# The tail of sublayer 5 (state-space sublayer of a twelve-sublayer network) as one program in halves of four token tiles

## Chip, cores and metric

The kernel runs on 1 core of one Trainium2 chip, as one program launched once. The metric is device time in microseconds (us) of one execution, the median over several runs. The input stays the same, 16 sequences of 64 tokens with 256 features, in float32.

## What is computed

Twelve sublayers (`L0_xattn` to `L3_ffn`) are added one after the other to a stream `x` of 1024 tokens x 256 features. The change lies in the fifth, `L1_attn`, and at the head of the sixth, `L1_ffn`. The fifth, cut to what matters here:

```python
n = layernorm(x)                         # plain, eps 1e-5
s = _ln(n, n1_g, n1_b)                   # second norm, feeds the scan; n itself is kept
y = selective_scan(silu(conv(s @ in_proj.T)))    # 256 channels, 16 states, 64 steps
y = (y + x_c * Dp) * silu(z)             # gating
h = y @ out_proj_w.T                     # output product
r = n + _ln(h, mnorm_g, mnorm_b)         # normalisation of the product
f = _ln(r, n2_g, n2_b)
r = r + leaky_relu(f @ ffn_w1.T) @ ffn_w2.T      # 256 -> 1024 -> 256, slope 0.01
x = x + (r + _ln(r, n3_g, n3_b) @ fe_w.T + fe_b)
```

The sixth sublayer begins with `layernorm(x)` and uses ternary weights (`round(W / mean|W|)` clipped to -1..1) that are prepared while the fifth runs.

## The kernel before

Tokens lie in eight tiles of 128 (tokens on the partitions): `x_tok` is the stream `x`, `xn_tok` a normalised copy, `sub_inner_stream` (`s` in the code) the inner stream `r`. Turned copies with features on the partitions are `xn_feat`, `sub_u` (scan output), `sub_z` (gate) and `sub_leaky_hidden` (8 chunks of 128 hidden features x 1024 tokens). `banks` is the PSUM memory, 8 banks of 512 float32. `weights` holds the weights of this sublayer and of the next.

Each engine (TensorE PE, VectorE DVE, ScalarE ACT, GpSimd POOL, SyncE SP) has its own list of instructions, and semaphores order them. A stage is one `nc.Block()`: all engines meet at its end. After most stages `k.clear()` lets SP set each semaphore that was used back to zero, one instruction each, and all engines meet again. In the sublayer's tail no engine starts a stage before all have ended the one ahead of it. There is no scheduler: the code's order is the engines' order.

From the end of the scans on, `layer4_attn` runs these stages one by one over all eight tiles:

1. gating `u * z` on VectorE (L2970);
2. `token_product` with `wout` (PE L2633), copied to `xn_tok` (DVE L2974);
3. `normalize` without turning: statistics L151, their aggregate L154, variance L156, square root on ScalarE L195, reciprocal L159, scaling L175;
4. times `mg`, plus `mb`, plus the inner stream (L2984, L2985);
5. `normalize` of the inner stream, turned by PE (L221) and brought back by ScalarE with scale and shift (L210);
6. `project`: 16 units of 512 tokens x 128 hidden features (PE L250), copied by ScalarE (L260), leaky by VectorE (L2991);
7. `token_product` with `w2` (PE L2633), added to the inner stream (L2994); beside it `TernaryIntegers` prepares the next sublayer's weights: sums of absolute values (ACT L2159), their total (PE L2164), scales (L2170 to L2172) and six passes of 128x2048 (L2175 to L2177) through `xn_tok`;
8. `normalize` of the inner stream, turned;
9. `token_product` with `fe`, then three additions a tile (L3000, L3002, L3003).

Then the next sublayer's `normalize` (stage 10) takes statistics of `x_tok` again, since 5 is not in `FRESH` (sublayers whose statistics were already taken by the one before).

## Time and profile before

| | |
|---|---|
| median of 3 runs | 2941.28 us (2940.17 to 2944.24) |
| profiled execution, its own time | 2932.6 us |
| its span, first to last instruction | 2930.7 us |
| from the gating (stage 1) to the end of stage 10's scaling | 1528.88 to 1655.82 us of the span |
| mean granted clock of TensorE | 0.856 of full speed |

In the rows below, start and duration are in us from the span's start. Text in square brackets is the engine's idle time ahead of the instruction and what ended it; "PEq L84" stands for the meeting at a stage's end. A float32 matmul shows as two rows of MATMUL in the counts, except for the transposes.

### The profile page before, as it was taken

Reading aid. Unit: us, or ns where it says so; the run is one execution under the profiler, and the core shown is the slowest. Engines: PE = TensorE matmul, PEld = TensorE weight load, DVE = VectorE, ACT = ScalarE, POOL = GpSimd, SP = SyncE. Lnnn points to the kernel's source line nnn. Section 1 sums busy time; section 2 is a strip of 40 time slices with the busy share of each in tenths; the row PEclk is TensorE's granted clock in tenths of the full one; section 3 lists DMA queues with packets and bytes.
Section 4 is the critical chain, followed back from the end, with each engine's and each line's share of the span. In section 5 each row is a group of like instructions: output and inputs, shape, how many; then the busy total and the mean of one; then the engine's idle time right before and its main releaser. Section 6 shows DMA issues by size and latency. Waiting matters only on the chain. (4 is left out here: it accounts for less than half of the span.)

```text
span 2930.7 us, 41836 instructions
## 1 busy us (share of the span) xinstructions
PE 2090.6 (71%) x14948; PEld 1418.4 (48%) x14948; DVE 2089.2 (71%) x5311; ACT 1097.8 (37%) x2265; POOL 900.1 (31%) x616
## 2 busy tenths in 40 slices
PE   6577777777668579975666568798886766466668
PEld 3355555555546367762124346447775454111135
DVE  3999999999945464555984766673553345798984
ACT  2334343433323224434332356442333334433322
POOL 2222222222204110002870022044330032398960
PEclk8788888888868689997898789998997789697989
DMA  4111111111110015420000023100000200000000
GB/s 176 54 58 62 58 62 58 62 58 62 58 38 3 31 42 201 174 106 34 0 0 1 9 93 100 48 0 1 1 1 1 74 30 30 0 1 0 0 0 15
DMA packets 41766, 131.95 MB, mean 45 GB/s; under 512 B 4448, under 2 KB 10720, under 8 KB 35680
## 3 DMA queue, kind: packets, MB, share of 16 engines
q1 hardware_dynamic: 41568, 129.36, 11.9%
q8 instruction: 118, 1.93, 0.3%
q14 instruction: 80, 0.66, 0.1%
HBM read 82.16 MB, written 47.19 MB: 44 GB/s over the span
## 5 line engine op out<-in xcount | busy, mean ns | idle before, releaser
L2910 POOL TENSOR_TENSOR sub_drive<-sub_delta_u,xn_tok 128x512 f32<-128x512 f32 x192 | 402.6, 2136 | 53.2 <-ACT xn_tok L2891 53.2
L989 DVE MATCH_REPLACE8 sub_topk_work<-sub_topk_best,sub_topk_work 128x256 f32<-128x256 f32 x896 | 356.3, 409 | 0.0
L2879 PE MATMUL banks<-sub_state_out,ident 128*128 128x512 f32 x384 | 254.1, 752 | 138.6 <-DVE sub_state_out L2930 137.6
L2920 DVE TENSOR_TENSOR_SCAN sub_state<-sub_decay,sub_drive 128x512 f32<-128x512 f32 x192 | 318.8, 1662 | 19.0 <-POOL sub_drive L2910 19.0
L982 DVE MAX8 sub_topk_best<-sub_topk_work 128x8 f32<-128x256 f32 x896 | 312.6, 411 | 0.0
L1035 POOL TENSOR_TENSOR sub_probs<-sub_probs,sub_topk_work 128x1024 f32<-128x1024 f32 x32 | 75.6, 2362 | 583.1 <-ACT sub_topk_work L610 583.1
L2879 PEld LDWEIGHTS banks<-sub_state_out,ident 128*128 128x128 f32 x384 | 69.6, 219 | 296.3 <-DVE sub_state_out L2930 293.8
L2897 ACT ACTIVATE sub_decay<-sub_delta,sub_neg_a 128x504 f32 x192 | 133.4, 713 | 161.0 <-DVE sub_state L2920 161.0
L487 PE MATMUL banks<-fold,sub_own_out 128*128 128x64 f32 x64 | 21.8, 443 | 208.6 <-DVE sub_own_out L660 208.6
L868 PE MATMUL banks<-ctx_feat,weights 128*128 128x256 f32 x512 | 149.6, 446 | 12.1 <-ACT weights L909 12.1
L875 PE MATMUL banks<-weights,ctx_feat 128*128 128x512 f32 x256 | 132.9, 646 | 10.9 <-ACT weights L909 10.9
L868 PEld LDWEIGHTS banks<-ctx_feat,weights 128*128 128x128 f32 x512 | 113.9, 229 | 31.5 <-ACT weights L909 13.0
L909 ACT COPY weights<-banks 128x512 f32<-128x512 f32 x128 | 74.5, 582 | 140.4 <-PE banks L868 80.2
L2930 DVE TENSOR_TENSOR sub_state_out<-sub_state,banks 128x512 f32<-128x512 f32 x192 | 125.6, 656 | 0.0
L487 PEld LDWEIGHTS banks<-fold,sub_own_out 128*128 128x128 f32 x64 | 15.8, 308 | 226.9 <-DVE sub_own_out L660 226.9
L221 PE MATMUL banks<-ident,xn_tok 128*128 128x128 f32 x208 | 47.0, 418 | 103.0 <-DVE xn_tok L175 103.0
L250 PE MATMUL banks<-xn_feat,weights 128*128 128x512 f32 x160 | 78.0, 650 | 26.1 <-PEq L84 26.1
L1858 DVE RECIPROCAL sub_row_inverse<-banks 128x256 f32<-128x256 f32 x32 | 56.3, 1758 | 56.4 <-PE banks L1803 56.4
L2872 PE MATMUL banks<-sub_bc_split,sub_row_pick 96*128 x128 | 50.3, 488 | 63.7 <-PEq L84 58.5
L221 PEld LDWEIGHTS banks<-ident,xn_tok 128*128 128x128 f32 x208 | 41.5, 221 | 109.7 <-DVE xn_tok L175 109.2
L577 ACT ACTIVATE sub_oT<-banks,weights 128x64 f32<-128x64 f32 x32 | 10.1, 314 | 220.3 <-PE banks L487 220.3
L3288 POOL TENSOR_TENSOR weights<-weights 128x512 f32<-128x512 f32 x40 | 43.0, 1092 | 138.4 <-ACT weights L3439 110.8
(555 smaller groups left out, 5165.8 us busy)
## 6 DMA issues: line engine op xcount, KB each, us to landing
kv<-weights SPq DMA_DIRECT2D x144, 256.0 KB, 2.0
sub_kv_pairs<-kv SPq DMA_DIRECT2D x32, 1024.0 KB, 6.3
kv<-weights SPq DMA_DIRECT2D x16, 512.0 KB, 2.6
sub_kv_pairs<-kv SPq DMA_DIRECT2D x16, 512.0 KB, 3.6
ctx_feat<-in_ctxT SPq DMA_DIRECT2D x1, 4096.0 KB, 15.7
sub_kv_pairs<-kv SPq DMA_DIRECT2D x16, 256.0 KB, 3.9
sub_ctx_rows<-in_ctx SPq DMA_DIRECT2D x1, 4096.0 KB, 14.1
weights<-in_w SPq DMA_DIRECT2D x1, 3771.0 KB, 20.4
```

Of the source, the lines that this page charges most:

```text
L221: last = nc.tensor.transpose(k.banks[:, CHUNKS * h + c, t * P:(t + 1) * P], k.xn[:, 4 * h + t, c * P:(c + 1) * P], k.ident[:, :])
L250: last = nc.tensor.matmul(k.banks[0:m, n % 4, :], w[:, c, col:col + m], src[:, c, h * BANK:(h + 1) * BANK], start=(c == 0), stop=(c == chu ...
L868: last = nc.tensor.matmul(out, self.wk3[:, c, f:f + P], k.ctxT[:, c, keys], **flags)
L875: last = nc.tensor.matmul(bank, k.ctxT[:, c, part], self.wv3[:, c, n % 2 * BANK:(n % 2 + 1) * BANK], **flags)
L982: step(nc.vector.max(best[:, i, :], src[:, i, :]))
L989: step(nc.vector.match_replace(work[:, g % 2, i, :], best[:, i, :], src[:, i, :], NEG))
L1035: nc.gpsimd.tensor_tensor(a.probs[:, g % 2], a.probs[:, g % 2], work[:, g % 2], ALU.subtract).then_inc(k.sem("picked_ready"), 1)
L2879: nc.tensor.matmul(k.banks[:, c, :], k.ident[:, :], part[:, i % NP, :], start=(n == 0), stop=(n == STATES - 1)).then_inc(k.sem("parts_used ...
L2897: nc.scalar.activation(decay[:, i % NB, :].rearrange("p (b s) -> p b s", s=SEQ)[:, :, 1:], delta[:, c, cols].rearrange("p (b s) -> p b s", ...
L2910: nc.gpsimd.tensor_tensor(drive[:, i % ND, :], du[:, c, cols], brow[:, n % (AHEAD + 1), :], ALU.mult).then_inc(k.sem("drive_ready"), 1)
L2920: nc.vector.tensor_tensor_scan(state[:, i % NS, :], decay[:, i % NB, :], drive[:, i % ND, :], 0.0, ALU.mult, ALU.add).then_inc(k.sem("scan ...
L2930: nc.vector.tensor_tensor(part[:, m % NP, :], state[:, m % NS, :], c_bank(n), ALU.mult).then_inc(k.sem("parts_ready"), 1)
```

## The change

The nine stages become one block, `inner_tail`, with one `k.clear()` behind it. The work is cut into halves of four tiles, and the engines' orders are written out by hand, with instructions of one half between those of the other.

- Statistics of the output product are read directly from PSUM, and the eight products stay there, two tiles a bank. The scaling is split: (product - mean) * `mg`, then times the inverse deviation plus the inner stream. The copy L2974 and the passes of L2984 and L2985 are gone.
- GpSimd, idle before in this part, adds `feb` to `x_tok` and `mb` to the inner stream at the start, and each inner tile to `x_tok` once its branch is in.
- Statistics of each finished tile of `x_tok` are taken at once, and 5 joins `FRESH`.
- `TernaryIntegers` works in the gate's tile `sub_z` in place of `xn_tok`; its six passes are spread over the branch products.
- `u` and `z` are allocated ahead of the scan's other tiles. The scans are unchanged.

```diff
-FRESH = {2, 4, 7, 8, 9, 10, 11}
+FRESH = {2, 4, 5, 7, 8, 9, 10, 11}
...
+def inner_tail(k, ctx, w, u, z, s, hidden):
...
+    UNIT_BANKS, TILE_BANKS = (0, 1, 4, 5), (2, 3, 6, 7)
...
+        @block.tensor
...
+            gated_product(0)
+            gated_product(1)
+            turn(1, 0, 4)
+            for n in range(7):
+                unit(n)
+            turn(1, 1, 6)
+            for n in range(7, 2 * nh):
+                unit(n)
+                if n == 9:
+                    pe.wait_ge(k.sem("norm1_back"), 4)
+                    ints.pe(pe)
+            for t in range(6):
+                branch(t)
+            pe.wait_ge(k.sem("hidden_copied"), 2 * nh)
+            turn(2, 0, 0)
+            branch(6)
+            end(0)
+            branch(7)
+            pe.wait_ge(k.sem("norm2_back"), 2)
+            turn(2, 1, 0)
+            end(1)
...
+        @block.scalar
...
+            root(0, 0)
+            root(1, 0)
+            back(1, 0, 4, w["n2g"], w["n2b"])
+            root(0, 1)
+            for n in range(5):
+                copy(n)
+            root(1, 1)
+            copy(5)
+            copy(6)
+            back(1, 1, 6, w["n2g"], w["n2b"])
+            copy(7)
+            act.wait_ge(k.sem("gated_ready"), 2)
+            ints.act(act)
+            for n in range(8, 2 * nh):
+                copy(n)
...
+        @block.gpsimd
+        def _(pool):
+            nc.gpsimd.tensor_tensor(k.x[:, :, :], k.x[:, :, :], w["feb"].unsqueeze(1).broadcast_to([P, TILES, D]), ALU.add).then_inc(k.sem("x_biased"), 1)
+            for h in range(2):
+                nc.gpsimd.tensor_tensor(s[:, 4 * h:4 * h + 4, :], s[:, 4 * h:4 * h + 4, :], w["mb"].unsqueeze(1).broadcast_to([P, 4, D]),
+                                        ALU.add).then_inc(k.sem("s_biased"), 1)
+            pool.wait_ge(k.sem("x_biased"), 1)
+            for t in range(TILES):
+                pool.wait_ge(k.sem("branch_added"), t + 1)
+                nc.gpsimd.tensor_tensor(k.x[:, t, :], k.x[:, t, :], s[:, t, :], ALU.add).then_inc(k.sem("stream_added"), 1)
...
+            def stream(h):
+
+                inverse(0, h)
+                dve.wait_ge(k.sem("s_biased"), h + 1)
+                for t in half(h):
+                    last = nc.vector.scalar_tensor_tensor(k.xn[:, t, :], product(t), mv[:, 0, t, 0:1], w["mg"], ALU.subtract, ALU.mult)
+                link(last)
+                for t in half(h):
+                    last = nc.vector.scalar_tensor_tensor(s[:, t, :], k.xn[:, t, :], rate[:, 0, t:t + 1], s[:, t, :], ALU.mult, ALU.add)
...
+            def end(t):
+                dve.wait_ge(k.sem("end_ready"), t + 1)
+                dve.wait_ge(k.sem("stream_added"), t + 1)
+                nc.vector.tensor_tensor(k.x[:, t, :], k.x[:, t, :], k.banks[:, 4 + t % 2, 0:D], ALU.add).then_inc(k.sem("end_added"), 1)
+                dve.wait_ge(k.sem("end_added"), t + 1)
+                nc.vector.bn_stats(k.stats[:, t, :], k.x[:, t, :])
+
+            for h in range(2):
+                cols = slice(h * BANK, (h + 1) * BANK)
+                nc.vector.tensor_tensor(u[:, :, cols], u[:, :, cols], z[:, :, cols], ALU.mult).then_inc(k.sem("gated_ready"), 1)
```

TensorE's order before, from the scans' end to the last product (`sub_u` output product, `ident` transposes, `sub_leaky_hidden` branch product):

```order
L2633 MATMUL banks<-weights,sub_u 128x256 x16
L221 MATMUL banks<-ident,xn_tok 128x128 x16
L250 MATMUL banks<-xn_feat,weights 128x512 x32
L2633 MATMUL banks<-weights,sub_leaky_hidden 128x256 x32
L2164 MATMUL banks<-weights 128x2
L2633 MATMUL banks<-weights,sub_leaky_hidden 128x256 x32
L221 MATMUL banks<-ident,xn_tok 128x128 x16
L2633 MATMUL banks<-weights,xn_feat 128x256 x16
```

The same stretch of TensorE in the change, without a meeting of the engines in it:

```order
L3000 MATMUL banks<-weights,sub_u 128x256 x16
L3008 MATMUL banks<-ident,xn_tok 128x128 x8
L3018 MATMUL banks<-xn_feat,weights 128x512 x14
L3008 MATMUL banks<-ident,xn_tok 128x128 x8
L3018 MATMUL banks<-xn_feat,weights 128x512 x6
L2163 MATMUL banks<-weights 128x2
L3018 MATMUL banks<-xn_feat,weights 128x512 x12
L3029 MATMUL banks<-weights,sub_leaky_hidden 128x256 x48
L3008 MATMUL banks<-ident,xn_tok 128x128 x8
L3029 MATMUL banks<-weights,sub_leaky_hidden 128x256 x8
L3039 MATMUL banks<-weights,xn_feat 128x256 x8
L3029 MATMUL banks<-weights,sub_leaky_hidden 128x256 x8
```

After these stand eight transposes and the last eight matmuls of the end product. The transposes of the second half moved behind seven units, and the first half of the end product moved ahead of the last branch tile.

VectorE's order in the change from the scans' end to the scaling of the first half (`sub_tail_*` are the statistics, `sub_tail_rate` the inverse deviations):

```order
L3180 TENSOR_TENSOR sub_u<-sub_u,sub_z 128x2x512 x2
L3135 BN_STATS sub_tail_stats<-banks 128x6 x4
L3122 BN_AGGR sub_tail_meanvar<-sub_tail_stats 128x2 x4
L3125 TENSOR_SCALAR sub_tail_rate<-sub_tail_meanvar 128x4
L3130 RECIPROCAL sub_tail_rate<-sub_tail_rate 128x4
L3143 SCALAR_TENSOR_TENSOR xn_tok<-banks,sub_tail_meanvar,weights 128x256 x4
L3146 SCALAR_TENSOR_TENSOR sub_inner_stream<-xn_tok,sub_tail_rate,sub_inner_stream 128x256 x4
L3149 BN_STATS sub_tail_stats<-sub_inner_stream 128x6 x4
L3122 BN_AGGR sub_tail_meanvar<-sub_tail_stats 128x2 x4
L3125 TENSOR_SCALAR sub_tail_rate<-sub_tail_meanvar 128x4
L3135 BN_STATS sub_tail_stats<-banks 128x6 x2
L3130 RECIPROCAL sub_tail_rate<-sub_tail_rate 128x4
```

Four scalings of 128x256 (L3156) follow. Before, all eight tiles passed each of these steps, with a meeting between stages.

GpSimd, which had nothing between the scans and the seventh sublayer, has these from the scans' end on, the first three without a wait:

```order
L3107 TENSOR_TENSOR x_tok<-x_tok,weights 128x2048
L3109 TENSOR_TENSOR sub_inner_stream<-sub_inner_stream,weights 128x1024 x2
L3114 TENSOR_TENSOR x_tok<-x_tok,sub_inner_stream 128x256 x8
```

So the additions of `feb`, of `mb` and of the inner stream to `x_tok` moved from VectorE to GpSimd, and the first of them stands beside VectorE's gating. On SP eight runs of clears (28 instructions in all: 3, 4, 1, 5, 2, 5, 5 and 3) become one of 28 behind `inner_tail`. The run behind each pass of the scans, ahead of the gating, has 7 in both.

## Rows read from the trace of the kernel before

**Rows 1.** The page: busy us, share of the span and instructions of each engine.

```profile
PE 2090.6 (71%) x14948; PEld 1418.4 (48%) x14948; DVE 2089.2 (71%) x5311; ACT 1097.8 (37%) x2265; POOL 900.1 (31%) x616
```

**Rows 2.** Busy us by stretch: length; PE, PEld, DVE, ACT, POOL; granted clock; DMA.

```profile
1528.80:1541.20 12.40, 8.58 (x32) 7.02 (x32) 5.70 (x9) 0.01 (x1) 0.00 (x0) 0.86 0.00 0
1541.20:1566.80 25.60, 3.67 (x16) 3.25 (x17) 20.35 (x59) 5.00 (x9) 0.00 (x0) 0.60 0.00 1
1566.80:1596.50 29.70, 27.70 (x64) 12.07 (x64) 11.09 (x16) 9.56 (x16) 0.00 (x0) 1.00 0.00 1
1596.50:1626.00 29.50, 28.19 (x130) 24.33 (x130) 11.08 (x17) 4.00 (x4) 0.00 (x0) 1.00 0.00 1
1636.00:1648.80 12.80, 8.84 (x32) 7.15 (x32) 9.72 (x24) 0.00 (x0) 0.00 (x0) 0.80 0.00 0
```

**Rows 3.** Timeline, stages 1 and 2: start, duration, instruction, idle time.

```profile
1528.88 2.29 DVE L2970 TENSOR_TENSOR sub_u<-sub_u,sub_z 128x2048 f32<-128x2048 f32 x1 [1.09 <-PEq L84]
1531.47 8.58 PE L2633 MATMUL banks<-weights,sub_u 128*128 128x256 f32 x32 [5.25 <-PEq L2966]
...
1536.62 0.43 DVE L2974 COPY xn_tok<-banks 128x256 f32<-128x256 f32 x1 [0.44 <-PE banks L2633]
```

**Rows 4.** Timeline, stage 5 and the head of stage 6.

```profile
1556.54 1.40 DVE L151 BATCH_NORM_STATS2 ln_stats<-sub_inner_stream 128x6 f32<-128x256 f32 x4 [0.63 <-PEq L84]
...
1558.59 0.21 ACT L195 ACTIVATE ln_rstd<-ln_rstd 128x4 f32<-128x4 f32 x1 [13.17 <-DVE ln_rstd L156]
...
1560.60 1.38 DVE L175 TENSOR_SCALAR xn_tok<-sub_inner_stream,ln_meanvar,ln_rstd 128x256 f32<-128x256 f32 x4
...
1561.07 3.67 PE L221 MATMUL banks<-ident,xn_tok 128*128 128x128 f32 x16 [21.02 <-DVE xn_tok L175]
...
1562.86 1.45 ACT L210 ACTIVATE xn_feat<-banks,weights 128x512 f32<-128x512 f32 x2 [2.14 <-PE banks L221]
...
1566.82 27.70 PE L250 MATMUL banks<-xn_feat,weights 128*128 128x512 f32 x64 [2.08 <-PEq L84]
```

**Rows 5.** Timeline, stage 7.

```profile
1596.51 1.91 ACT L2159 ACTIVATE xn_tok<-weights 128x2048 f32<-128x2048 f32 x1 [1.35 <-PEq L84]
...
1600.27 0.42 DVE L2994 TENSOR_TENSOR sub_inner_stream<-sub_inner_stream,banks 128x256 f32<-128x256 f32 x1 [4.39 <-PE banks L2633]
...
1603.74 0.42 DVE L2994 TENSOR_TENSOR sub_inner_stream<-sub_inner_stream,banks 128x256 f32<-128x256 f32 x1 [3.04 <-PE banks L2633]
...
1624.75 0.42 DVE L2994 TENSOR_TENSOR sub_inner_stream<-sub_inner_stream,banks 128x256 f32<-128x256 f32 x1 [1.54 <-PE banks L2633]
```

**Rows 6.** Timeline, the last addition of stage 9 and stage 10.

```profile
1647.75 0.42 DVE L3003 TENSOR_TENSOR x_tok<-x_tok,sub_inner_stream 128x256 f32<-128x256 f32 x1
...
1654.44 1.38 DVE L175 TENSOR_SCALAR xn_tok<-x_tok,ln_meanvar,ln_rstd 128x256 f32<-128x256 f32 x4
```

**Rows 7.** Whole span, by line and form: GpSimd's addition, one VectorE form (count, busy us, mean ns).

```profile
L1593 POOL TENSOR_TENSOR x_tok<-x_tok,weights 128x2048 f32<-128x2048 f32 x1 | 4.6, 4556 | 0.0
...
L1849 DVE SCALAR_TENSOR_TENSOR x_tok<-banks,sub_gate_tanh,x_tok 128x256 f32<-128x256 f32 x2 | 1.0, 484 | 6.4 <-PE banks L1765 6.4
```

**Rows 8.** Timeline, GpSimd and VectorE side by side ahead of the scans.

```profile
1325.96 1.80 POOL L2788 MEMSET sub_decay<- 128x2048 f32 x1 [215.64 <-SPq L2729]
...
1326.00 0.19 DVE L2797 TENSOR_TENSOR sub_row_picks<-ident 96x32 f32<-96x32 f32 x1 [1.07 <-PEq L84]
...
1363.04 2.35 POOL L2791 TENSOR_TENSOR sub_delta_u<-sub_softplus_e,sub_delta_u 128x1024 f32<-128x1024 f32 x1 [0.63 <-DVE sub_delta_u L2824]
...
1363.53 2.93 DVE L2827 TENSOR_TENSOR sub_delta_u<-sub_delta_u,sub_softplus_e 128x1024 f32<-128x1024 f32 x1 [0.57 <-ACT sub_softplus_e L2784]
...
1368.90 1.22 DVE L2827 TENSOR_TENSOR sub_delta_u<-sub_delta_u,sub_softplus_e 128x1024 f32<-128x1024 f32 x1
```

**Rows 9.** Timeline, a stage head behind 44 clears, statistics already taken (sublayer 9).

```profile
2272.70 0.18 DVE L154 BATCH_NORM_AGGREGATE ln_meanvar<-ln_stats 128x2 f32<-128x6 f32 x1 [3.04 <-PEq L84]
...
2273.89 0.21 ACT L195 ACTIVATE ln_rstd<-ln_rstd 128x8 f32<-128x8 f32 x1 [7.29 <-DVE ln_rstd L156]
```

More of the change, by code:

```diff
@@ L2164, in pe, with scales, dve @@
         k.nc.tensor.matmul(k.banks[:, 7, 0:2], self.w["ones"], self.tot, start=True, stop=True).then_inc(k.sem("total_ready"), 1)
[L2166 to L2174 removed]
+    def scales(self, dve, link):
+        k, nc, ws = self.k, self.k.nc, self.ws
+        dve.wait_ge(k.sem("total_ready"), 1)
+        link(nc.vector.tensor_scalar(ws[:, 0:2], k.banks[:, 7, 0:2], 1.0 / (HIDDEN * D), 1e-5, ALU.mult, ALU.max))
+        link(nc.vector.reciprocal(ws[:, 2:4], ws[:, 0:2]))
+        nc.vector.tensor_scalar(ws[:, 4:6], ws[:, 0:2], 1.0 / QB, None, ALU.mult).then_inc(k.sem("scales_read"), 1)
+    def dve(self, dve, link, m):
+        nc, ws, work, i = self.k.nc, self.ws, self.work, m // 3
+        if m % 3 == 0:
             link(nc.vector.tensor_scalar(work, self.flat[i], ws[:, 2 + i:3 + i], ROUND, ALU.mult, ALU.add))
+        elif m % 3 == 1:
             link(nc.vector.tensor_scalar(work, work, ROUND, 1.0, ALU.subtract, ALU.min))
+        else:
             link(nc.vector.tensor_scalar(self.ints[i], work, -1.0, None, ALU.max))
@@ L2959, in layer4_attn @@
         s = k.inner_stream
+        u = k.sb(ctx, "u", [P, CHUNKS, TOKENS])
+        z = k.sb(ctx, "z", [P, CHUNKS, TOKENS])
         with ExitStack() as inner:
-            a = ScanInputs(k, inner, CHUNKS)
-            u = a.u
-            z = k.sb(inner, "z", [P, CHUNKS, TOKENS])
+            a = ScanInputs(k, inner, CHUNKS, u)
             scan_opening(k, a, w, z)
             selective_scan(k, inner, a, w["skip"])
-            with nc.Block() as block:
-                @block.vector
-                def _(dve):
-                    nc.vector.tensor_tensor(u[:, :, :], u[:, :, :], z[:, :, :], ALU.mult)
@@ L2971, in layer4_attn @@
-            h_tok = k.xn
-            def keep(dve, link, t, psum):
-                nc.vector.tensor_copy(h_tok[:, t, :], psum).then_inc(k.sem("tile_used"), 1)
-            token_product(k, u, w["wout"], CHUNKS, keep)
-        normalize(k, src=k.xn, turn=False)
-        with nc.Block() as block:
-            @block.vector
-            def _(dve):
-                link = linker(dve, k.sem("dve_step"))
-                for op, row in ((ALU.mult, w["mg"]), (ALU.add, w["mb"])):
-                    link(nc.vector.tensor_tensor(k.xn[:, :, :], k.xn[:, :, :], row.unsqueeze(1).broadcast_to([P, TILES, D]), op))
-                nc.vector.tensor_tensor(s[:, :, :], s[:, :, :], k.xn[:, :, :], ALU.add)
@@ L2986, in layer4_attn @@
-        k.clear()
-        normalize(k, src=s, scale=w["n2g"], shift=w["n2b"])
-        hidden = k.sb(ctx, "leaky_hidden", [P, HIDDEN // P, TOKENS])
-        project(k, [(w["w1"], c * P, hidden[:, c, :], None, ACT.Identity) for c in range(HIDDEN // P)],
-                then=lambda part: nc.vector.scalar_tensor_tensor(part, part, 0.01, part, ALU.mult, ALU.max))
-        def add_s(dve, link, t, psum):
-            nc.vector.tensor_tensor(s[:, t, :], s[:, t, :], psum, ALU.add).then_inc(k.sem("tile_used"), 1)
@@ L2996, in layer4_attn @@
-        token_product(k, hidden, w["w2"], HIDDEN // P, add_s, TernaryIntegers(k, k.next_weights, k.next_loaded))
-        normalize(k, src=s, scale=w["n3g"], shift=w["n3b"])
-        def last(dve, link, t, psum):
-            nc.vector.tensor_tensor(s[:, t, :], s[:, t, :], psum, ALU.add).then_inc(k.sem("tile_used"), 1)
-            dve.wait_ge(k.sem("tile_used"), t + 1)
-            link(nc.vector.tensor_tensor(s[:, t, :], s[:, t, :], w["feb"], ALU.add))
-            nc.vector.tensor_tensor(k.x[:, t, :], k.x[:, t, :], s[:, t, :], ALU.add)
```

172 lines of the change are left out of this document (157 added, 15 removed).

## The prediction

> **What bounds the kernel now.** I read the page first. TensorE and VectorE are both busy for 71% of the span [rows 1], a mean over many stages that doesn't tell what this tail is worth. So I cut the tail into its stages and compared busy times and the granted clock [rows 2]. From 1541.20 to 1566.80, 25.6 us, VectorE is busy for 20.35 and TensorE for 3.67: a pure vector stretch. From 1566.80 to 1626.00 TensorE is busy for 27.70 of 29.70 and 28.19 of 29.50 us at the full clock, while VectorE does 11 us of work in each. GpSimd does nothing. At both ends the stages alternate, one engine waiting for the other. Nothing of another sublayer covers the tail, so what is saved there is saved in the whole.
>
> The timeline gives the four pieces that I compare. The gating starts at 1528.88 [rows 3] and the first hidden unit at 1566.82 [rows 4]: 37.9 us. The last branch tile is added at 1624.75, and its matmuls end some 0.25 us before, at 1624.5 [rows 5]: 57.7 us. The last addition ends at 1648.17, which makes 23.7 us, and the next sublayer's scaling at 1655.82, 7.65 us more [rows 6]. Together 126.9 us.
>
> **The opening, part by part.** In the change the chain to the first unit runs over four tiles. Its terms:
>
> - GpSimd's addition of `feb` takes 4.56 us [rows 7]. At a stage head GpSimd starts 0.04 us ahead of VectorE (1325.96 against 1326.00), and a VectorE addition of two SBUF tiles that met a running GpSimd addition took 2.93 us where the same form alone took 1.22: it ended 1.07 us behind GpSimd's end at 1365.39 [rows 8]. The gating is such an instruction, so I put the whole addition ahead of it: 4.55 us. The bounds are 0 (VectorE gets in first) and 9.1 (both gating halves wait, each for one large addition).
> - Half the gating: 1.15, half of 2.29 [rows 3].
> - From the first product matmul to the fourth tile's hand-over: 1536.62 - 1531.47 = 5.15, slow first matmuls included, plus 0.1 [rows 3].
> - Two statistics 0.75, from there to the square root 0.65 (2.05 us from the first of four statistics to the root, less 1.40), root and reciprocal 0.45 [rows 4].
> - Scaling from PSUM, four of 0.484 us [rows 7], overlapping as four of 0.41 do in 1.40 [rows 4]: 1.7. The second scaling with the inner stream, a form not in the trace: between 1.4 and 1.9, taken at 1.7 as for the first.
> - Statistics to the root 2.05, a pair of statistics queued ahead of the reciprocal 0.75 (it hides the root), reciprocal 0.2, four scalings 1.4, the last transposes 0.5, two passes back through ScalarE 1.45 with 0.25 of latency, 0.1 to TensorE [rows 4].
>
> Sum: 4.55+1.15+5.25+0.75+0.65+0.45+1.7+1.7+2.05+0.75+0.2+1.4+0.5+1.7+0.1 = 22.9 us. The two smaller additions (2.3 us each, half of 4.56) follow the gating on GpSimd and end 4.55+1.15+1.15+4.6 = 11.45 us after the start. VectorE waits for TensorE and then reads PSUM until about 12.1. I take their cost as 0. If every VectorE instruction were held by them it would be 4.6.
>
> The Trainium skill, page "SBUF — State Buffer", section "Who interferes with whom", states a lock: a VectorE instruction with two SBUF inputs and a GpSimd instruction that reads SBUF exclude each other for the whole instruction, and the one that starts first wins. By that rule too the two smaller additions cost nothing; by the row without it the sum would be up to 4.6 us more. The trace agrees with it in the one pair above, 2.93 us against 1.22.
>
> The first units may run at half clock. After a pause TensorE's last product stage had a mean clock of 0.80 and took 8.84 us [rows 2], where the unhindered pace of 0.87 a tile (0.43 of copy and 0.44 of wait [rows 3]) makes 6.9. So 0 to 1.9; I take 1.6. Opening: 24.5 us, against 37.9.
>
> **The dense stretch.** From the first unit on TensorE should hardly wait: 16 units of 27.70/16 = 1.73 us [rows 2] 27.7; eight transposes twice, half of 3.67 [rows 4] each, 3.6; eight branch tiles of 3.47 (1603.74 - 1600.27 [rows 5]) 27.8; four end tiles 3.5; the total of the absolute values 0.3. That total waits for ScalarE, which starts its two sums only behind the copy of unit 7: about 0.9 us plus 4.0 [rows 2] behind that unit, while TensorE has two units, 3.5, to do: 1.5. Sum 64.4 us, against 57.7 for less work. What covers the second half's normalisation are units 0 to 6, 12.1 us. VectorE needs about 11.3 from the first unit on: it ends its statistics and scalings (some 7 us), then stands at the root, which on ScalarE is behind the copy of unit 4 (8.6 + 0.85 us), then needs 1.7 more. So about 0.8 us of cover is left. In the rest of the stretch VectorE has 11 us of leaky passes [rows 2], 6.6 of branch additions with statistics and 7.5 of weight passes: far under 64.
>
> **The end.** Behind the last branch tile stand: addition 0.7, statistics 0.45, to the root 0.65, root and reciprocal 0.45, four scalings 1.4, transposes 0.8, ScalarE 1.7, start 0.1, four tiles 3.5, addition and statistics 1.1: 10.85 us, from [rows 4, 5] and the pace above. Half clock may cost 0 to 3.4 here (four tiles at twice 0.87); I take 1.5. Together 12.35, against 23.7 before.
>
> **The meeting and stage 10.** One run of 28 clears replaces eight short ones, of which only the last lies in this piece. With 7 clears the pause is 1.09 us [rows 3], with 44 it is 3.04 [rows 9]; between them 28 give 2.2. Stage 10 without statistics: 1.2 to the root [rows 9], 0.45, eight scalings 2.7 (twice 1.38 [rows 6]) = 4.3. Together 6.5, against 7.65.
>
> **Sum.** 24.5 + 64.4 + 12.35 + 6.5 = 107.8 us in place of 126.9: 19.1 less. The profiled execution would go from 2932.6 to 2913.5; its time is 8.7 us under the median of the runs, 2941.3, so that median goes to 2922.
>
> **Rivals.**
>
> *VectorE starts first.* Then the gating is not held. GpSimd's large addition runs behind it, and the first half's stream waits for GpSimd: gating 2.3, large 4.56, first smaller 2.3, about 9.2 us from the start, where products and statistics are ready at about 8.4. About 3 us are saved, not 4.55: 2919. For it speaks that 0.04 us is a thin lead, and that the stage head here stands behind a loop, where GpSimd may come later. Against it, GpSimd was ahead in the row.
>
> *The cover in the stretch fails.* With 0.8 us to spare for the second half's scalings, 4 us more on VectorE (contention with GpSimd, a root late behind a copy) would leave TensorE waiting some 3 us before its second transposes, and the same can happen at the first half's last normalisation. 4 to 6 us lost: 2927. If the first units are slow, ScalarE's root moves with them and the cover stays.
>
> *Slower.* TensorE's clock falls to half in the dense stretch, since its order now has short pauses and transposes between the units. The 62.9 us of work there, all but the 1.5 of waiting, would double: +63, about 2985. It decides as soon as 19 us of that work, 30%, run at half. Against it: in both stretches before, the clock was 1.00 with waits of the same size [rows 2].
>
> *Nothing.* The gain would have to be hidden by something that waits behind the tail. The stage after it starts only when all engines meet, and no transfer is awaited there; I see no such cover.
>
> **How the numbers follow.** The sum as it stands 0.6; VectorE first 0.2; the cover fails 0.15; nothing 0.03; slower 0.02. The predicted time is 2922. The range 2914 to 2932 takes in both near rivals and the bounds of the clock terms (5.3 us in all, of which 3.1 are taken) and of the lock; it leaves out the last two cases and the doubled lock. A change of 0.2%, 5.9 us, is about what a measurement can tell from none. Faster by more than that: 0.95; within it 0.03; slower 0.02.
>
> **What would show it.** Gating in the new trace: the first of its two instructions takes some 5.7 us with GpSimd's addition beside it (right), or 1.2 (the rival). The first unit starts about 23 us behind the gating. TensorE from the first unit to the last branch tile takes 66 us with one visible wait, ahead of the total. The pause behind the block is 2.2 us. The forecast fails if TensorE has long waits ahead of the second transposes, if GpSimd's tile additions are held by VectorE so long that the end product's additions wait, or if the granted clock is under 1.00 for most of the stretch.

## The result, and the profile after

| | before | after |
|---|---|---|
| median, same chip | 2940.73 us (2939.49 to 2944.24, 4 runs) | 2921.69 us (2921.22 to 2926.77, 4 runs) |
| ratio, with its 95% interval | | 0.9937 (0.9920 to 0.9954) |
| profiled execution, its own time | 2932.6 us | 2921.42 us |
| its span | 2930.7 us | 2919.6 us |
| gating to the end of stage 10's scaling | 126.95 us | 108.10 us |

The forecast was 2922 us. The medians differ by 19.0 us and the tail by 18.85, but the two spans only by 11.1: in the profiled execution of after, the code ahead of the gating took 4.2 us more (it starts at 1533.09, not at 1528.88) and the code behind stage 10 another 3.5. A second profile of after starts the gating at 1537.16, 4.1 us later still, and takes 3.4 us less behind the tail than the first; its tail has 108.05 us. So single spans move by several us in code that nobody touched, and what I compare below is the tail's own length. In the change it came back within 0.05 us. In the kernel before it came back once, at 126.98 us, and was 130.30 in a third profile (last experiment), so a difference between two tails is sure only where the clock of TensorE ran alike in both.

The page of after, its row of busy us, share and instructions. It is nearly that of [rows 1]; a gain in the order of work hardly shows in it:

```profile
PE 2094.8 (72%) x14948; PEld 1419.5 (49%) x14948; DVE 2083.6 (71%) x5291; ACT 1096.1 (38%) x2264; POOL 916.2 (31%) x627
```

Busy us by stretch of after (columns as in [rows 2]): the opening, units, branch products, the end, stage 10.

```profile
1532.90:1555.46 22.56, 10.60 (x41) 8.58 (x41) 18.78 (x43) 3.19 (x6) 9.69 (x3) 0.75 0.00 1
1555.46:1588.60 33.14, 31.96 (x75) 14.25 (x76) 17.09 (x41) 14.06 (x23) 0.00 (x0) 0.91 0.00 0
1588.60:1621.00 32.40, 32.25 (x153) 27.77 (x151) 20.00 (x40) 2.24 (x4) 5.08 (x7) 1.00 0.00 1
1621.00:1634.60 13.60, 8.67 (x24) 6.64 (x24) 6.28 (x20) 1.65 (x3) 0.72 (x1) 0.62 0.00 0
1634.60:1641.20 6.60, 0.00 (x0) 0.00 (x0) 3.73 (x19) 0.21 (x1) 0.00 (x0) 0.65 0.30 102
```

TensorE is busy for 64.2 of the 65.5 us in the second and third row, and VectorE and GpSimd do their work beside it. The clock is the other thing to see: 0.91 among the units and 0.62 at the end, where [rows 2] had 1.00 in the dense part.

The timeline of after, opening and first units:

```profile
1533.05 3.81 POOL L3107 TENSOR_TENSOR x_tok<-x_tok,weights 128x2048 f32<-128x2048 f32 x1 [9.52 <-SPq L2992]
1533.09 7.79 DVE L3180 TENSOR_TENSOR sub_u<-sub_u,sub_z 128x1024 f32<-128x1024 f32 x2 [1.09 <-PEq L84]
1536.82 5.92 POOL L3109 TENSOR_TENSOR sub_inner_stream<-sub_inner_stream,weights 128x1024 f32<-128x1024 f32 x2
...
1537.99 8.63 PE L3000 MATMUL banks<-weights,sub_u 128*128 128x256 f32 x32 [7.56 <-DVE sub_u L3180]
...
1543.27 0.76 DVE L3135 BATCH_NORM_STATS2 sub_tail_stats<-banks 128x6 f32<-128x256 f32 x2 [1.04 <-PE banks L3000]
...
1551.48 1.38 DVE L3156 TENSOR_SCALAR xn_tok<-sub_inner_stream,sub_tail_meanvar,sub_tail_rate 128x256 f32<-128x256 f32 x4
...
1551.95 1.97 PE L3008 MATMUL banks<-ident,xn_tok 128*128 128x128 f32 x8 [5.33 <-DVE xn_tok L3156]
...
1555.46 8.80 PE L3018 MATMUL banks<-xn_feat,weights 128*128 128x512 f32 x13 [1.54 <-ACT xn_feat L3077]
...
1559.28 0.58 ACT L3083 COPY sub_leaky_hidden<-banks 128x512 f32<-128x512 f32 x1 [3.78 <-PE banks L3018]
...
1562.14 0.58 ACT L3083 COPY sub_leaky_hidden<-banks 128x512 f32<-128x512 f32 x1 [2.28 <-PE banks L3018]
```

The two gating instructions of after by themselves (duration least/median/largest in ns):

```profile
L3180 DVE TENSOR_TENSOR sub_u<-sub_u,sub_z x2: 3015/3932/4849, 1533.1 to 1537.9; 128x1024 f32<-128x1024 f32 x2
```

GpSimd leads by 0.04 us and VectorE's first gating half waits for its whole addition: 4.85 us, where the whole gating took 2.29 [rows 3]. GpSimd's two smaller additions end at 1542.74. The first product matmul starts 4.90 us behind the gating's start, the first unit 22.37.

The timeline of after, the total of the absolute values and the end:

```profile
1570.53 1.04 PE L3008 MATMUL banks<-ident,xn_tok 128*128 128x128 f32 x8
...
1577.98 0.35 PE L2163 MATMUL banks<-weights 128*128 128x2 f32 x2 [1.18 <-ACT sub_z L2158]
...
1588.58 20.96 PE L3029 MATMUL banks<-weights,sub_leaky_hidden 128*128 128x256 f32 x96
...
1620.96 0.42 DVE L3167 TENSOR_TENSOR sub_inner_stream<-sub_inner_stream,banks 128x256 f32<-128x256 f32 x1 [1.53 <-PE banks L3029]
...
1623.51 1.94 PE L3008 MATMUL banks<-ident,xn_tok 128*128 128x128 f32 x8 [2.66 <-DVE xn_tok L3156]
...
1626.98 6.73 PE L3039 MATMUL banks<-weights,xn_feat 128*128 128x256 f32 x16 [1.54 <-ACT xn_feat L3077]
...
1637.15 0.64 DVE L154 BATCH_NORM_AGGREGATE ln_meanvar<-ln_stats 128x2 f32<-128x6 f32 x8 [2.52 <-PEq L84]
```

The four end tiles take 6.73 us, which is 1.68 a tile where 0.87 was the pace at full clock.

### The profile page after: what moved, and what is told of

Same layout as the page of the kernel before. It is cut to its first block and busy times, and to the rows that moved or that the text cites. A ratio compares the mean times of both kernels' runs of the same rounds, so it can differ in the third digit from the quotient of the medians.

```text
span 2919.6 us, 41691 instructions
## 1 busy us (share of the span) xinstructions
PE 2094.8 (72%) x14948; PEld 1419.5 (49%) x14948; DVE 2083.6 (71%) x5291; ACT 1096.1 (38%) x2264; POOL 916.2 (31%) x627
## 5 line engine op out<-in xcount | busy, mean ns | idle before, releaser
L1035 POOL TENSOR_TENSOR sub_probs<-sub_probs,sub_topk_work 128x1024 f32<-128x1024 f32 x32 | 75.5, 2359 | 583.2 <-ACT sub_topk_work L610 583.2
L868 PE MATMUL banks<-ctx_feat,weights 128*128 128x256 f32 x512 | 149.1, 444 | 10.6 <-ACT weights L909 10.6
L221 PE MATMUL banks<-ident,xn_tok 128*128 128x128 f32 x176 | 40.2, 421 | 75.6 <-DVE xn_tok L175 75.6
L2875 PE MATMUL banks<-sub_bc_split,sub_row_pick 96*128 x128 | 44.2, 436 | 64.2 <-PEq L84 58.5
L1825 ACT ACTIVATE sub_probs<-banks,sub_rowmax 128x256 f32<-128x256 f32 x128 | 50.1, 474 | 91.7 <-DVE sub_rowmax L1843 91.7
L875 PEld LDWEIGHTS banks<-weights,ctx_feat 128*128 128x128 f32 x256 | 52.1, 212 | 59.4 <-issue 42.4
```

Of the source, the lines that this page charges most:

```text
L868: last = nc.tensor.matmul(out, self.wk3[:, c, f:f + P], k.ctxT[:, c, keys], **flags)
L875: last = nc.tensor.matmul(bank, k.ctxT[:, c, part], self.wv3[:, c, n % 2 * BANK:(n % 2 + 1) * BANK], **flags)
L1035: nc.gpsimd.tensor_tensor(a.probs[:, g % 2], a.probs[:, g % 2], work[:, g % 2], ALU.subtract).then_inc(k.sem("picked_ready"), 1)
```

## The experiments

Each row is one profile; it gives the tail (gating's start to the end of stage 10's scaling) and its pieces, in us. "Units" reaches from the first unit to the last branch tile (0.22 us behind the start of its last matmul), "end" from there to the last addition or its statistics.

| kernel | opening | units | end | meeting, stage 10 | tail | median, ratio to before (95%) |
|---|---|---|---|---|---|---|
| before | 37.94 | 57.74 | 23.61 | 7.65 | 126.95 | 2940.73 |
| after | 22.37 | 65.24 | 13.94 | 6.56 | 108.10 | 2921.69, 0.9937 (0.9920 to 0.9954) |
| after, again | 22.33 | 65.23 | 13.93 | 6.55 | 108.05 | 2920.77, 0.9932 (0.9914 to 0.9950) |
| gates_first | 20.98 | 64.04 | 13.03 | 6.55 | 104.60 | 2920.39, 0.9932 (0.9914 to 0.9951) |
| gates_first_late | 18.83 | 65.29 | 13.96 | 6.56 | 104.64 | 2915.22, 0.9910 (0.9888 to 0.9932) |
| warm | 22.45 | 62.27 | 10.31 | 6.55 | 101.58 | 2914.63, 0.9911 (0.9892 to 0.9929) |
| join | 32.63 | 64.38 | 12.61 | 6.55 | 116.17 | 2925.47, 0.9938 (0.9921 to 0.9956) |
| dve_adds | 20.33 | 64.62 | 13.05 | 6.56 | 104.56 | 2917.46, 0.9909 (0.9895 to 0.9923) |
| best | 18.14 | 60.85 | 10.31 | 6.55 | 95.85 | 2910.16, 0.9886 (0.9870 to 0.9902) |
| best2 | 18.28 | 61.11 | 10.31 | 6.55 | 96.26 | 2914.78, 0.9911 (0.9891 to 0.9931) |

The rows from after again to warm ran beside a before of 2939.76 us, the next three beside one of 2942.79, best2 beside one of 2938.81. The ratio of after above is to 2940.73.

**The change again.**

> The changed kernel once more, unaltered. In the first pair of profiles the tail (gating to the end of stage 10's scaling) went from 126.9 to 108.1 us, 18.8 less, but the span only from 2930.7 to 2919.6, 11.1 less; the medians went down by 19.0. Theory A: the code outside the tail is the same and its time differs by several us from one execution to the next; then this profile has a tail of 108 +- 1 us, and the rest may lie elsewhere by some us. Theory B: the change makes the rest slower by 7.7 us (the scans' tiles lie at other addresses); then the second pass of the scans is again 1.6 us longer than before (79.1 against 77.4) and the pieces behind the tail are again some 3.5 us longer. Time in both cases 2920 to 2924.

It gave the same ratio and the same tail. That is the yardstick for the rest.

**The hold at the start.** In gates_first, GpSimd waits for both gating halves and adds `mb` ahead of `feb`; gates_first_late holds `feb` back further, until eight leaky passes are done.

```diff
         def _(pool):
-            nc.gpsimd.tensor_tensor(k.x[:, :, :], k.x[:, :, :], w["feb"]...).then_inc(k.sem("x_biased"), 1)
+            pool.wait_ge(k.sem("gated_ready"), 2)
             for h in range(2):
                 nc.gpsimd.tensor_tensor(s[...], s[...], w["mb"]...).then_inc(k.sem("s_biased"), 1)
+            pool.wait_ge(k.sem("leaky_ready"), 8)      # gates_first_late only
+            nc.gpsimd.tensor_tensor(k.x[:, :, :], k.x[:, :, :], w["feb"]...).then_inc(k.sem("x_biased"), 1)
```

> GpSimd waits for both halves of the gating, then adds mb in two halves, then feb over all of x. The same work in another order. If a running GpSimd addition holds every VectorE instruction that reads and writes SBUF in this form, the tiny variance instruction included (128x4), the gating takes 2.4 us in place of 7.8, but the feb addition then runs from 6.9 to 11.4 us behind the gating's start and holds the variance instruction, which would be due at 7.4, until 11.4, where it stands now. Net 0 +- 0.5 us against the changed kernel. If only instructions with two SBUF tiles are held, the variance passes and the kernel is 4 us faster than the changed one.

> As gates_first, but GpSimd begins the feb addition only when eight leaky passes are done, inside TensorE's dense stretch. If the hold by GpSimd is what lengthens the opening, the first hidden unit starts 3.5 to 4 us earlier behind the gating's start than in the changed kernel (22.4 us), and the kernel is 3.9 us faster than the changed one, some 2918. In the dense stretch one leaky pass of VectorE is held by up to 4.5 us, which costs nothing, since TensorE needs it much later. If the opening is bound by TensorE's slow first matmuls or by the chain behind them instead, and the hold is covered, no change.

The timeline of gates_first:

```profile
1532.17 2.36 DVE L3181 TENSOR_TENSOR sub_u<-sub_u,sub_z 128x1024 f32<-128x1024 f32 x2 [1.09 <-PEq L84]
...
1533.45 10.22 PE L3000 MATMUL banks<-weights,sub_u 128*128 128x256 f32 x32 [3.94 <-DVE sub_u L3181]
1534.61 3.95 POOL L3109 TENSOR_TENSOR sub_inner_stream<-sub_inner_stream,weights 128x1024 f32<-128x1024 f32 x2 [12.20 <-DVE sub_u L3181]
...
1538.51 3.81 POOL L3111 TENSOR_TENSOR x_tok<-x_tok,weights 128x2048 f32<-128x2048 f32 x1
...
1541.54 0.82 DVE L3126 TENSOR_SCALAR sub_tail_rate<-sub_tail_meanvar 128x4 f32<-128x4 f32 x1
```

And that of gates_first_late:

```profile
1531.74 2.36 DVE L3182 TENSOR_TENSOR sub_u<-sub_u,sub_z 128x1024 f32<-128x1024 f32 x2 [1.10 <-PEq L84]
...
1533.02 8.73 PE L3000 MATMUL banks<-weights,sub_u 128*128 128x256 f32 x32 [3.94 <-DVE sub_u L3182]
...
1539.61 0.17 DVE L3127 TENSOR_SCALAR sub_tail_rate<-sub_tail_meanvar 128x4 f32<-128x4 f32 x1
```

The product's stretch of gates_first, then that of gates_first_late (columns as in [rows 2]):

```profile
1533.45:1543.67 10.22, 10.22 (x32) 8.13 (x32) 4.81 (x14) 0.21 (x1) 7.72 (x3) 0.70 0.00 0
1533.02:1541.75 8.73, 8.73 (x32) 7.07 (x32) 4.82 (x15) 0.20 (x1) 3.95 (x2) 0.82 0.00 0
```

With GpSimd out of the way the gating takes 2.36 us, not 7.79, and the product starts 1.28 us behind it, not 4.90. The late form keeps that whole 3.6 us: its first unit comes 3.54 earlier.

In gates_first only 1.39 of it is left at the first unit. Up to here the two kernels issue the same instructions but for the addition of `feb`, so the 2.15 us between their openings can be taken apart. A VectorE instruction on four elements a partition takes 0.82 us in place of 0.17, until GpSimd's large addition ends at 1542.32; this is 0.65. The other 1.5 is the product: 10.22 us at a mean clock of 0.70 against 8.73 at 0.82, though it started 1.28 us behind the gating in both. That is hardly the edit's doing: dve_adds (below), in which no GpSimd instruction runs, has the same 10.22, best and best2 have 8.58 and 8.72. One execution has more of the product at 1.2 GHz than another, and these runs don't show what decides it. So of putting `feb` off, 0.65 us is shown.

Behind the first unit gates_first is 1.20 us shorter than after in the units, which return to full clock after one slow unit and not two, and 0.91 at the end. Both tails end up 3.5 us shorter; that they are equal is chance. The expectation for gates_first missed: it had the four-element instruction held for the whole of what the gating gained, or not at all. The medians agree for the late form (5.5 us less than after again, intervals overlapping) and not for the other (0.4 us less); the profiled execution of gates_first, 2913.22 us, lies 7 us under its own median, so that its tail in an ordinary execution stays unknown.

The Trainium skill, page "SBUF — State Buffer", section "Who interferes with whom", has the first comer hold the port pair that VectorE and GpSimd share for a whole instruction, and counts `tensor_scalar` among the forms that can take the pair, on conditions for its operands. The traces agree: 4.85 us for a gating half that met GpSimd against 1.2 for one that didn't, and 0.82 against 0.17 us for the four-element `TENSOR_SCALAR`.

**TensorE kept busy.** warm adds matmuls whose result nobody reads (identity by a part of `u`, 128x512 each) where TensorE would stand still.

```diff
+            def keep_warm(bank, n):
+                for _ in range(n):
+                    nc.tensor.matmul(k.banks[:, bank, :], k.ident[:, :], u[:, 0, 0:BANK], start=True, stop=True)
             gated_product(1)
+            keep_warm(6, 6)
             turn(1, 0, 4)
+            keep_warm(6, 2)
...
             branch(7)
+            pe.wait_ge(k.sem("branch_added"), 5)
+            keep_warm(2, 3)
             pe.wait_ge(k.sem("norm2_back"), 2)
             turn(2, 1, 0)
+            keep_warm(2, 1)
             end(1)
```

> Twelve extra matmuls of 128x512 into idle banks, whose results nobody reads: six ahead of the first half's transposes, two behind them, three behind the last branch tile, one behind the last transposes. TensorE is then never long without work. In the changed kernel the first two units took 6.4 us where two at full clock take 3.4, and the last four end tiles 6.7 where four take 3.5. If these are the price of the lowered clock (half from 1551.2 to 1561.4 and from 1622.9 to 1633.1), 3.0 and 2.5 to 3.2 us come back, less some tenths for extra matmuls that end late: 5 us faster than the changed kernel, about 2916.5. If the clock does not follow, or the slowness has another cause, 0 to 1 us slower.

First the granted clock of after (busy us by stretch, as above) where its units begin and where its end tiles run:

```profile
1551.20:1561.40 10.20, 7.91 (x15) 4.06 (x16) 8.28 (x31) 2.12 (x4) 0.00 (x0) 0.50 0.01 2
1622.90:1633.10 10.20, 8.05 (x22) 6.45 (x23) 3.65 (x11) 1.45 (x2) 0.00 (x0) 0.50 0.00 0
```

Then warm: most of the units, the rest up to the last branch tile, the end.

```profile
1553.43:1582.00 28.57, 27.39 (x72) 12.50 (x72) 16.39 (x40) 13.48 (x22) 0.00 (x0) 1.00 0.00 0
1582.00:1615.70 33.70, 33.70 (x158) 28.61 (x157) 20.64 (x40) 2.82 (x5) 5.07 (x7) 1.00 0.00 0
1615.70:1626.10 10.40, 8.63 (x33) 4.96 (x31) 6.30 (x20) 1.65 (x3) 0.73 (x1) 1.00 0.01 2
```

And rows of warm's timeline:

```profile
1544.97 5.31 PE L3045 MATMUL banks<-sub_u,ident 128*128 128x512 f32 x12
1550.47 1.41 PE L3008 MATMUL banks<-ident,xn_tok 128*128 128x128 f32 x8 [0.18 <-DVE xn_tok L3165]
...
1555.43 0.59 ACT L3092 COPY sub_leaky_hidden<-banks 128x512 f32<-128x512 f32 x1 [1.98 <-PE banks L3018]
...
1621.36 3.73 PE L3039 MATMUL banks<-weights,xn_feat 128*128 128x256 f32 x16 [0.68 <-ACT xn_feat L3086]
```

In after the clock fell to its lower level, 1.2 GHz, at the end of a wait of 5.33 us ahead of the transposes, and again in a wait of 2.66 us at the end. In warm it stays at 2.4 GHz: the first unit is copied 2.00 us after its start instead of 3.82, the four end tiles take 3.73 us instead of 6.73. The units' part is 2.97 us shorter and the end 3.63, in all 6.6 us, and the tail is 6.5 us shorter; the median is 6.1 us under that of after again on the same chip, though the intervals of the two ratios overlap. The edit is the extra matmuls alone, and the granted clock went up with them, so the clock's price in this tail, 6.6 us with the transposes, is shown by one pair of traces and borne out by the medians.

**The cover of the second half.** join puts the second half's transposes ahead of all units and has every unit wait for both halves, as the stages of before did. ScalarE's second root and second way back move ahead of its first copy in the same way.

```diff
-                    pe.wait_ge(k.sem("norm1_back"), 2 * (h + 1))
+                    pe.wait_ge(k.sem("norm1_back"), 4)
...
             turn(1, 0, 4)
-            for n in range(7):
-                unit(n)
             turn(1, 1, 6)
-            for n in range(7, 2 * nh):
+            for n in range(2 * nh):
                 unit(n)
```

> The same instructions, but TensorE turns the second half and waits for it before the first hidden unit, and ScalarE brings it back before the first copy. This takes away the overlap of the second half's normalisation with units 0 to 6 and leaves the smaller number of vector passes, the direct reading of PSUM and the missing meetings. In the changed kernel VectorE ends the second half's statistics 5.6 us behind the first unit's start; root, scaling, transposes and the way back add 4.2. So the first unit starts 9.8 us later, 32.2 us behind the gating; the stretch loses one row of transposes (0.9), and the tail is 117 us, 9 us longer than 108.1, still 10 us under the 126.9 of before. If the gain came from fewer passes and fewer meetings alone, the overlap being swallowed by waits elsewhere, the tail would be within 2 us of 108.

TensorE's second transposes, the first units and the last end tiles of join:

```profile
1562.46 1.97 PE L3008 MATMUL banks<-ident,xn_tok 128*128 128x128 f32 x8 [8.27 <-DVE xn_tok L3151]
1565.97 14.39 PE L3018 MATMUL banks<-xn_feat,weights 128*128 128x512 f32 x26 [1.54 <-ACT xn_feat L3075]
...
1636.47 5.57 PE L3039 MATMUL banks<-weights,xn_feat 128*128 128x256 f32 x16 [1.54 <-ACT xn_feat L3075]
```

TensorE now waits 8.27 us for the second half. The first unit comes 32.63 us behind the gating instead of 22.37, and the rest gives back 2.2 us; the tail has 8.07 us more. Of what is given back, 1.2 us lie in the last end tiles, 5.57 us against 6.73, which here ran less long at the lower clock. So of the 18.85 us some 8 to 9 come from running one half's units beside the other's normalisation. By the median join keeps a ratio of 0.9938, which is hardly to be told from after's, so this figure rests on one trace of each kernel.

**Who does the additions.** dve_adds takes GpSimd out of the tail; VectorE does `mb` behind the gating, `feb` behind the last leaky pass, and the inner stream's tiles between the weight passes.

```diff
-        @block.gpsimd
-        def _(pool):
...
+            for h in range(2):
+                nc.vector.tensor_tensor(s[...], s[...], w["mb"]...).then_inc(k.sem("s_biased"), 1)
             product_stats(0)
...
+            nc.vector.tensor_tensor(k.x[:, :, :], k.x[:, :, :], w["feb"]...).then_inc(k.sem("x_biased"), 1)
             for t in range(4):
                 branch(t)
+                add_stream(t)
...
```

> GpSimd does nothing: VectorE itself adds mb (two additions of 128x1024 ahead of the first statistics, where it waits some 2.5 us for TensorE), feb (128x2048 behind the last leaky pass) and the eight inner tiles to x (in its waits for branch tiles). If the hold between the engines is the whole cost of GpSimd's part and VectorE has idle time to spare, the tail is that of gates_first_late, 104.6 +- 0.7 us, although VectorE has some 8 us more work. If GpSimd's help is needed, the tail is longer than the changed kernel's 108.1.

Its tail of 104.56 us is that of gates_first, and so is the long product:

```profile
1539.43 10.22 PE L3000 MATMUL banks<-weights,sub_u 128*128 128x256 f32 x32 [3.94 <-DVE sub_u L3174]
```

VectorE has room in the opening while the first product runs (1540.43 to 1542.78) and in the branch part. What GpSimd's help brought over this is nothing that the tail shows, and where it met the gating it cost 3.5 us.

**Statistics of the finished tiles.** undo_fresh takes 5 out of `FRESH` again and the statistics out of `end`.

```diff
-FRESH = {2, 4, 5, 7, 8, 9, 10, 11}
+FRESH = {2, 4, 7, 8, 9, 10, 11}
...
                 nc.vector.tensor_tensor(k.x[:, t, :], k.x[:, t, :], k.banks[:, 4 + t % 2, 0:D], ALU.add).then_inc(k.sem("end_added"), 1)
-                dve.wait_ge(k.sem("end_added"), t + 1)
-                nc.vector.bn_stats(k.stats[:, t, :], k.x[:, t, :])
```

> The changed kernel without one part: no statistics of x_tok in the tail, and sublayer 6's normalisation takes them itself (5 not in FRESH). The two halves of that normalisation then cost 1.9 us more of statistics and 0.9 of split work than the one of the changed kernel, and the last tile's statistics (0.45 us) are gone from the block. The tail is 108.1 + 2.4 = 110.5 us. If the statistics in the tail cost as much as they save, 108 +- 0.3.

Stage 10 of undo_fresh on the timeline, with two groups of four statistics again:

```profile
1641.71 1.41 DVE L151 BATCH_NORM_STATS2 ln_stats<-x_tok 128x6 f32<-128x256 f32 x4 [2.54 <-PEq L84]
...
1643.65 1.40 DVE L151 BATCH_NORM_STATS2 ln_stats<-x_tok 128x6 f32<-128x256 f32 x4
...
1647.28 1.38 DVE L175 TENSOR_SCALAR xn_tok<-x_tok,ln_meanvar,ln_rstd 128x256 f32<-128x256 f32 x4
```

Its scaling ends at 1648.66, 6.95 us behind the stage's start against 4.05 in after (1637.15 to 1641.20); less the last tile's 0.45 us of statistics in `end` this is 2.5 us, and its tail is 110.63 us, 2.5 more than after's. It ran once, in 2927.21 us.

With join this accounts for 10.6 of the 18.85 us in after's tail. No run takes the rest apart, some 8 us: the passes and the copy that are gone, the direct reading of PSUM, the missing meetings and the interleaved end.

**All that helped, together.** best is gates_first_late and warm, with the total of the absolute values moved two units later on TensorE (`n == 11` in place of `n == 9`), where its sums are ready. best2 is warm, the later total and dve_adds.

> gates_first_late and warm together, and the total of the absolute values behind unit 11 in place of unit 9. The first gave a tail of 104.6 us, the second 101.6, against 108.1; the wait ahead of the total was 1.2 us. If the three gains are independent, the tail is 108.1 - 3.5 - 6.5 - 1.2 = 96.9 us and the kernel 11 us faster than the changed one, about 2910. If the gaps filled by the extra matmuls are partly the time in which GpSimd held VectorE, less: 99 us.

> dve_adds, warm and the later total together, so GpSimd does nothing. dve_adds had the tail of gates_first_late (104.56 and 104.64 us), and best, with gates_first_late in it, 95.85. So 96 +- 1.5 us: TensorE's first matmuls at half clock may take up to 1.5 us more or less by where the clock's change falls. If VectorE's 8 us of added work no longer fits once TensorE waits less, 98 or more.

Two rows of best's timeline, the total and its neighbour:

```profile
1563.57 8.84 PE L3018 MATMUL banks<-xn_feat,weights 128*128 128x512 f32 x20
1572.25 0.28 PE L2163 MATMUL banks<-weights 128*128 128x2 f32 x2
```

The wait ahead of the total is gone, and the tail has 95.85 us, 12.25 less than after's: 4.23 in the opening, 4.39 in the units, 3.63 at the end. The sum of the single gains had made it 96.9. The ratio to before, 0.9886 (0.9870 to 0.9902), lies apart from the intervals of after and of after again; best is faster than both before and after. best2 has the same tail within 0.4 us, and its ratio of 0.9911 is a little worse; it ran on another chip, so I don't rank the two.

**Before again, and the tiles' addresses.** before_again and before_third are before unchanged. before_moved is before with `u` and `z` allocated ahead of the scan's other tiles, as the change has them. They are here since one pass of the scans (from the middle of the scans to the gating) takes 73.9 us in before and 75.57 in after.

```diff
+        u = k.sb(ctx, "u", [P, CHUNKS, TOKENS])
+        z = k.sb(ctx, "z", [P, CHUNKS, TOKENS])
         with ExitStack() as inner:
-            a = ScanInputs(k, inner, CHUNKS)
-            u = a.u
-            z = k.sb(inner, "z", [P, CHUNKS, TOKENS])
+            a = ScanInputs(k, inner, CHUNKS, u)
```

> The kernel before once more, unaltered. Two profiles of the changed kernel have tails of 108.10 and 108.05 us, while what lies ahead of the tail took 1533.1 and 1537.2 us and what lies behind it 1278.4 and 1275.0. If the untouched code simply varies from one execution to the next (theory A), this one has a tail of 126.9 +- 0.3 us again, and the parts ahead (1528.9 in the first profile) and behind (1274.9) can differ by several us. If the change slows the untouched code (theory B), they stay within 1 us of the first profile, and the second pass of the scans takes 73.9 us again, not 75.6.

> The kernel before with one part of the change alone: u and z are allocated ahead of the scan's other tiles. Two profiles of before show 73.9 and 74.1 us from the second pass' first scan to the gating; of eight profiles with the change six show 75.6 and two 74.0. If the addresses cause it, 75.6 here; if it is chance, 74.0 or 75.6 and nothing follows from one of them alone. The tail stays at 126.9 in both cases.

> The kernel before a third time, for the second pass of the scans: 75.6 us would show that the longer pass needs no part of the change; 74.0 would leave it open. Tail 126.9 us, and the parts ahead and behind within the spread seen so far (1528.9 to 1538.2 and 1274.7 to 1282.8 us).

The pass took 74.11 us in before_again and before_third and 73.95 in before_moved, so the new addresses don't always lengthen it. More doesn't follow from one profile, for the change doesn't always lengthen it either: 74.02 in warm and 74.01 in join, 75.5 to 75.7 in the eight others, after among them. What picks one of the two lengths, and whether the addresses have a part in it, is open. before_again's ratio to other runs of before was 0.9993 (0.9981 to 1.0004), its tail 126.98 us.

before_third's tail was 130.30 us and before_moved's 132.33, on that other chip. The waits are those of before; TensorE's slow part is longer. First the head of before_third's unit stage (columns as in [rows 2]), then a stretch of before_moved's branch product, TensorE's rows for the units and that product in before_moved, and last the product's row in before:

```profile
1574.09:1578.00 3.91, 3.91 (x6) 1.82 (x7) 0.00 (x0) 0.49 (x1) 0.00 (x0) 0.63 0.01 4
1603.92:1607.33 3.41, 3.41 (x10) 2.70 (x9) 0.00 (x0) 3.38 (x3) 0.00 (x0) 0.50 0.01 2
...
1571.12 30.43 PE L250 MATMUL banks<-xn_feat,weights 128*128 128x512 f32 x64 [2.08 <-PEq L84]
1603.56 15.78 PE L2633 MATMUL banks<-weights,sub_leaky_hidden 128*128 128x256 f32 x64 [2.00 <-PEq L84]
...
1596.53 14.10 PE L2633 MATMUL banks<-weights,sub_leaky_hidden 128*128 128x256 f32 x64 [2.00 <-PEq L84]
```

In before_third units and branches took 59.17 us in place of 57.74, and the opening 1.2 more. In before_moved the units took 30.43 us where [rows 4] has 27.70, and the first half of the branch product 15.78 where before had 14.10: the clock was at 0.50 for 3.41 us in the middle of the dense stretch, behind the same wait of 2.00 us that before passes at 1.00. The same kernel loses another amount to the clock from one execution to the next. The page "TensorE: Matmul & The Clock Gate" of the Trainium skill, section "What's actually happening", says that the number of matmuls that one kernel runs cold differs from run to run; these traces agree, 57.74 against 59.17 us for the same work of one kernel. best and best2, on two chips, differ by 0.4 us only, which fits with how little of theirs runs at the lower clock.

## Why the prediction was right, and which terms were not

The mechanism held: the tail shrank by what the order of work let go, and the median moved by as much. The sum came out at 108.10 against 107.8, but that closeness is luck. The clock took 3.5 us more than was taken for it, and three other terms were too long by 0.5, 2.1 and 0.5 us.

- **Opening without the clock: 22.9 said, 22.37 measured.** The hold was there as forecast, by the whole of GpSimd's addition, but that addition took 3.81 us and not the 4.56 of [rows 7]: the product started 4.90 us behind the gating, not 5.70. That VectorE would start first (rival, 0.2) did not happen, here or in the four other profiles with this order: GpSimd led by 0.04 to 0.05 us each time. I said that the gating's second half would not be held. It was, 3.02 us, as the two engines took turns; TensorE had the first half to work on and no one waited. The "cost 0" of the two smaller additions held.
- **The clock: 3.1 said (1.6 and 1.5), 6.6 measured.** This is the step that failed in size. In the units the loss was 2.97 us, above the bound of 1.9 that I had from one product stage [rows 2]. Only 3.4 of that stage's 8.84 us were at the lower clock; here the whole first unit and most of the second were, nearly 6 us. At the end the loss was 3.63, where 1.5 was taken and 3.4 the bound: 3.0 are in the four tiles (6.73 against 3.73 in warm) and the rest in the transposes ahead of them, which I had not priced. An average clock of 0.80 over a stage is no price for a chain that falls wholly into the slow part.
- **Units and branches without the clock: 64.4 said, 62.27 measured** (65.24 less 2.97). Transposes were the term: eight of them lengthen TensorE's work by 0.87 us (1570.53 to the next unit at 1571.40), where I took half of a 3.67 us row at a clock of 0.60 that was paced by VectorE's scalings [rows 4]. Over both groups this makes 1.9 us too much. The wait ahead of the total was 1.18 us, said 1.5. The second half's tiles were scaled 0.85 us before TensorE wanted them, said 0.8, so the cover held (rival, 0.15).
- **End without the clock: 10.85 said, 10.31 in warm. Meeting and stage 10: 6.5 said, 6.56 measured** (pause 2.52 with 28 clears, said 2.2; the stage 4.05, said 4.3).
- **Slower** did not come: from the third unit to the last branch tile the clock was 1.00. That such a fall can happen is shown all the same by before_moved, where it cost 1.7 us in the branch product, far from the 19 us that this rival needed. **Nothing** did not come either.

The gain of 19.0 us in the median agrees with the 18.85 of one pair of tails, but this agreement too is not shown to be more than luck. The tail of before was 126.95 and 126.98 us in two executions that were 8 and 4 us faster than their medians, and 130.30 in one of 2940.99 us. So the tail's gain in ordinary executions may be some us above 18.85, with as much lost elsewhere. That the profiled span would give the whole of it, 2913.5, was wrong: it was 2921.42 us, for the untouched code around it took 7.7 us more in that execution. The same part differs between two profiles of after, by 4.1 us ahead of the tail and 3.4 behind it, so this is at least in part chance; whether some of it belongs to the change is open, since the code behind the tail took 1274.7 to 1283.6 us in the kernels of the changed form and 1273.9 to 1277.2 in those of the old.

## What to carry to other kernels

Price a pause of TensorE by what runs right behind it: a short chain between two waits can lie wholly at 1.2 GHz, and matmuls that nobody reads, put into the wait, buy it back (6.5 us of tail for twelve of them here). Price one engine's duration from a stretch where it was the bound and at full clock, not from one in which it was fed slowly. Before work is given to GpSimd, see which VectorE instruction on the path it meets; if VectorE has room, leave it there. Before a difference of one or two us between two traces is put down to an edit, compare the granted clock in that stretch.

## What was unexpected of the hardware

- GpSimd and VectorE took turns: neither kept the pair over two instructions in a row. The two gating halves took 4.85 and 3.02 us and GpSimd's two additions 5.92 together, where each engine alone needs 2.36 and 3.95.
- A `TENSOR_SCALAR` on four elements a partition was held by GpSimd's addition, 0.82 us instead of 0.17.
- GpSimd's addition of `feb`, 128x2048 float32, took 3.81 us in each of the eight profiles that have it, beside VectorE's gating or alone, and 4.56 for another addition of the same form in [rows 7].
- Behind the same pause of 3.94 us the same 32 rows of product matmuls took 10.22 us in gates_first and dve_adds and 8.58 to 8.73 in gates_first_late, best and best2, as more or less of them ran at the lower clock.
